# Attention: steps of three scores, three maxima and one weighing or sum, with the maxima in three single banks

### Which function is being tuned?

```python
# layer 0: x = x + attention(group_norm(x))
xn = (x - mu) * rsqrt(var + EPS) * gamma + beta
qkv = einsum('bchw,oc->bohw', xn, w_qkv).reshape(b, 3, HEADS, DIM_HEAD, n)
q, k, v = qkv[:, 0] * SCALE, qkv[:, 1], qkv[:, 2]
sim = einsum('bhci,bhcj->bhij', q, k)          # 4096 x 4096 for each head
attn = softmax(sim, axis=-1)
out = einsum('bhij,bhcj->bhic', attn, v)
y = einsum('bchw,oc->bohw', out, w_out) + b_out
# layer 1: x = x + conv1(group_norm(x)): offsets by a 3x3 convolution, a bilinear
# gather of 9 taps for each pixel, a 1x1 product over channels and taps, group norm
```

### What does the change do?

A step is now three scores, not a tile: up to three jobs stand between and behind the scores, in three single banks used in rotation, and one block closes the step, a weighing or a sum (a second one when it is overdue by 6 scores). `quarter` turns a tile number into a step number. A weighing is due 5 scores after its tile's last score, a group's sum 16 scores after (before: two and four tiles). VectorE reads one bank at a time and follows the same steps; the taking of sums, the division, the projection and the statistics get new places. The work itself is the same.

```diff
-DIRECT, SUM_LAG, WEIGH_LAG = 2, 4, 2
+DIRECT, SUM_LAG, WEIGH_LAG, OVERDUE = 2, 16, 5, 6
...
-TAKE_AT, DIV_AT, DIV_PARTS = 3, 4, 4
-DIVIDE_GROUP, PROJECT_AT = 2, 13
+TAKE_AT, DIV_AT, DIV_PARTS = 4, 6, 4
+DIVIDE_GROUP, PROJECT_AT = 3, 16
...
+        SCORES = HEADS * ALL
+        AT_ONCE = len(SB)
+        QUARTERS = -(-SCORES // AT_ONCE)
+
+        def quarter(at):
+
+            return -(-HEADS * at // AT_ONCE)
+
+        LAST = quarter(ALL + STATS_AT) + 1
+
+        def max_due(q):
+
+            early, here = HEADS * (JT - LEAD), min(AT_ONCE * (q + 1), SCORES)
+            done = MAX_UNITS * here // early if here < early else MAX_UNITS + UNITS_A_TILE * (here - early) // HEADS
             return min(done, MAX_UNITS * (CHUNKS - 1))
...
+            order, here, turn, made = [], [[] for _ in range(LAST)], 0, 0
+
+            def put(q, kind, i):
                 nonlocal turn
-                order.append((kind, i, (AB if wide else AB[:1]) if turn == 0 else (C_BANK,)))
-                here[at].append(len(order) - 1)
-                turn = 1 - turn
-
-            for at in range(ALL + PROJECT_AT + 1):
-                k, jt = divmod(at, JT)
-                while at < ALL and made < max_due(at):
-                    left = MAX_UNITS - made % MAX_UNITS
-                    take = 2 if turn == 0 and left > 1 else 1
-                    put(at, "max", (made, take), take == 2)
-                    made += take
-                if k < CHUNKS - 1 and jt == NEG_AT:
+                order.append((kind, i, JOB_BANKS[turn:turn + 1]))
+                here[q].append(len(order) - 1)
+                turn = (turn + 1) % len(JOB_BANKS)
+
+            negs = [quarter(k * JT + NEG_AT) for k in range(CHUNKS - 1)]
+            projects = [quarter((k + 1) * JT + PROJECT_AT) for k in range(CHUNKS)]
+            for q in range(LAST):
+                while q < QUARTERS and made < max_due(q):
+                    put(q, "max", made)
+                    made += 1
+                if q in negs:
                     for h in range(HEADS):
-                        put(at, "neg", (k + 1, h))
-                if at >= JT and jt == PROJECT_AT:
+                        put(q, "neg", (negs.index(q) + 1, h))
+                if q in projects:
                     for o in range(CC):
-                        put(at, "project", (k - 1, o))
+                        put(q, "project", (projects.index(q), o))
...
-        AB, C_BANK = (2, 3), 7
+        JOB_BANKS = (2, 3, 7)
...
+        def plan_blocks():
+
+            due = [(HEADS * (at + 1) + WEIGH_LAG, 0, "weigh", at) for at in range(ALL)]
+            for k in range(CHUNKS):
+                due += [(HEADS * (k * JT + SUMG * (g + 1)) + SUM_LAG, 1, "group", (k, g)) for g in range(GROUPS)]
+                due += [(HEADS * (k + 1) * JT + WEIGH_LAG, 1 + j, "tile", (k, j)) for j in range(JT - DIRECT, JT)]
+            due.sort(key=lambda b: b[:2])
+            order, here = [], [[] for _ in range(LAST)]
+            for q in range(QUARTERS + 1):
+                now = AT_ONCE * (q + 1)
+                while due and (q == QUARTERS or due[0][0] <= now and (not here[q] or due[0][0] + OVERDUE <= now)):
+                    _, _, kind, i = due.pop(0)
+                    if kind == "weigh":
+                        here[q].append((kind, i))
+                    else:
+                        order.append((i[0], kind, i[1]))
+                        here[q].append(("sum", len(order) - 1))
...
+        weighed_in = [next(q for q in range(LAST) if ("weigh", (k + 1) * JT - 1) in blocks_at[q]) for k in range(CHUNKS)]
...
-                                nc.vector.reduce_max(flat[:, m:m + take],
-                                                     ps[:, at_banks[0]:at_banks[0] + take, :], AX.X).then_inc(mx_read, 1)
-                                if m + take == MAX_UNITS:
+                                nc.vector.reduce_max(flat[:, m:m + 1], bank, AX.X).then_inc(mx_read, 1)
+                                if m + 1 == MAX_UNITS:
...
-                    for at in range(ALL + STATS_AT + 1):
-                        k, jt = divmod(at, JT)
-                        if k and jt == WEIGH_LAG:
-                            take_weighed(k - 1)
-                        if at < len(jobs_at):
-                            do_jobs(at)
-                        if k and 0 <= jt - DIV_AT < DIV_PARTS:
-                            invert(k - 1, jt - DIV_AT)
-                        if k and jt == STATS_AT:
-                            x1_stats(k - 1)
+                    inverts = {quarter((k + 1) * JT + DIV_AT + part): (k, part)
+                               for k in range(CHUNKS) for part in range(DIV_PARTS)}
+                    stats = {quarter((k + 1) * JT + STATS_AT): k for k in range(CHUNKS)}
+                    for q in range(LAST):
+                        if q - 1 in weighed_in:
+                            take_weighed(weighed_in.index(q - 1))
+                        do_jobs(q)
+                        if q in inverts:
+                            invert(*inverts[q])
+                        if q in stats:
+                            x1_stats(stats[q])
...
                     def weigh(at):
                         k, jt = divmod(at, JT)
+                        pe.wait_ge(exp_done, HEADS * (at + 1))
                         if k and jt == 0:
...
+                    def blocks(q):
+                        for kind, i in blocks_at[q]:
+                            if kind == "weigh":
+                                weigh(i)
+                            else:
+                                sum_keys(i)
...
-                    for at in range(ALL):
-                        todo = jobs_at[at][:]
-                        for h in range(HEADS):
-                            scores(at, h)
-                            for n in todo[:(len(todo) + HEADS - 1 - h) // (HEADS - h)]:
-                                job(n)
-                            todo = todo[(len(todo) + HEADS - 1 - h) // (HEADS - h):]
-                            if h == 1:
-                                column_work(at)
-                    for at in range(ALL, ALL + PROJECT_AT + 1):
-                        if at < len(sums_at):
-                            column_work(at)
-                        for n in jobs_at[at]:
+                    for q in range(QUARTERS):
+                        todo = jobs_at[q]
+                        three = range(AT_ONCE * q, min(AT_ONCE * (q + 1), SCORES))
+                        for i, u in enumerate(three):
+                            if i < AT_ONCE - 1:
+                                for n in todo[i:i + 1]:
+                                    job(n)
+                            scores(u)
+                        for n in todo[min(len(three), AT_ONCE - 1):]:
+                            job(n)
+                        blocks(q)
+                    for q in range(QUARTERS, LAST):
+                        blocks(q)
+                        for n in jobs_at[q]:
                             job(n)
```

More of the change, by code:

```diff
@@ L316, in build @@
         ALL = CHUNKS * JT
-        def max_due(at):
-            early = JT - LEAD
-            done = MAX_UNITS * (at + 1) // early if at < early else MAX_UNITS + UNITS_A_TILE * (at + 1 - early)
+        SCORES = HEADS * ALL
[7 more added lines that the diff above has]
+            done = MAX_UNITS * here // early if here < early else MAX_UNITS + UNITS_A_TILE * (here - early) // HEADS
@@ L322, in max_due @@
             return min(done, MAX_UNITS * (CHUNKS - 1))
         def plan_jobs():
-            order, here, turn, made = [], [[] for _ in range(ALL + PROJECT_AT + 1)], 0, 0
-            def put(at, kind, i, wide=False):
+            order, here, turn, made = [], [[] for _ in range(LAST)], 0, 0
+            def put(q, kind, i):
                 nonlocal turn
-                order.append((kind, i, (AB if wide else AB[:1]) if turn == 0 else (C_BANK,)))
-                here[at].append(len(order) - 1)
-                turn = 1 - turn
@@ L360, in last_max @@
         def last_max(c):
[L361 to L375, removed]
+            return max(n for n, job in enumerate(jobs) if job[0] == "max" and job[1] // MAX_UNITS == c - 1)
+        def plan_blocks():
[14 more added lines that the diff above has]
+                        here[q].append(("sum", len(order) - 1))
             return order, here
-        sums, sums_at = sum_plan()
+        sums, blocks_at = plan_blocks()
         sums_to = [max(n for n, s in enumerate(sums) if s[0] == k) + 1 for k in range(CHUNKS)]
+        weighed_in = [next(q for q in range(LAST) if ("weigh", (k + 1) * JT - 1) in blocks_at[q]) for k in range(CHUNKS)]
         def attend():
@@ L480, in invert, with do_jobs @@
                             ins.then_inc(inverse_ready, 1)
-                    def do_jobs(at):
-                        for n in jobs_at[at]:
+                    def do_jobs(q):
+                        for n in jobs_at[q]:
```

(30 more changed lines are left out.)

### What does the profiler show before the change?

How to read it: one execution, slowest core, us unless ns; L and a number is a source line. 1 busy time by engine, 2 the same in 40 slices (tenths; PEclk the granted TensorE clock), 3 DMA queues, 4 the chain that set the end, 5 groups by cost and what they waited for, 6 DMA issues and landing times. The chain is left out here.

```text
span 1644.1 us, 16698 instructions; the slowest of 8 cores (1626.3 to 1644.1 us)
## 1 busy us (share of the span) xinstructions
PE 1145.5 (70%) x6144; PEld 388.9 (24%) x6144; DVE 1047.1 (64%) x1238; ACT 848.8 (52%) x1510; POOL 1107.2 (67%) x519
## 2 busy tenths in 40 slices
PE   2677999999999999999999998858748634000011
PEld 1342222222222222222222221115514212000000
DVE  4447877777777777777778730031636626996666
ACT  1355666766776676666667677711414314221213
POOL 0030776886886886886878889913581875888882
PEclk9888999999999999999999999979878757555555
DMA  8370000000000000000000000007899998765553
GB/s 244 87 150 20 1 1 11 1 1 11 1 1 10 1 1 10 1 0 11 1 1 1 1 1 1 0 1 196 234 298 279 310 263 231 248 179 159 167 159 114
DMA packets 118912, 140.09 MB, mean 85 GB/s; under 512 B 11732, under 2 KB 97838, under 8 KB 117550
## 3 DMA queue, kind: packets, MB, share of 16 engines
q0 software_dynamic: 23040, 75.52, 15.7%
q1 hardware_dynamic: 94494, 62.98, 14.2%
q10 hardware_dynamic: 1296, 0.53, 0.1%
HBM read 92.55 MB, written 46.45 MB: 85 GB/s over the span
## 5 line engine op out<-in xcount | busy, mean ns | idle before, releaser
L494 DVE TENSOR_REDUCE mx<-ps 128x2 f32<-128x1024 f32 (+1 forms) x601 | 554.2, 948 | 174.1 <-PE ps L592 163.7
L536 PE MATMUL ps<-queries,kk 99*128 99x512 f16 x1024 | 339.9, 385 | 20.9 <-ACT probs L460 3.9
L592 PE MATMUL ps<-kk,queries 96*128 96x512 f16 x896 | 294.0, 384 | 41.8 <-DVE mx L494 34.6
L460 ACT ACTIVATE wide<-ps,escale 128x512 f32<-128x512 f32 x344 | 215.8, 687 | 95.8 <-PE ps L536 95.5
L460 ACT ACTIVATE probs<-ps,escale 128x512 f32<-128x512 f32 x344 | 216.0, 688 | 93.1 <-PE ps L536 92.4
L1047 POOL DMA_INDIRECT wide<-tap_tables,widx x144 | 169.3, 1175 | 131.1 <-DMA tap_tables<-spare 45.8
L460 ACT ACTIVATE spare<-ps,escale 128x512 f32<-128x512 f32 x336 | 210.6, 687 | 88.2 <-PE ps L536 87.7
L967 PE MATMUL ps<-wc,kk 128*128 128x128 f32 (+2 forms) x528 | 162.2, 466 | 93.0 <-issue 78.7
L434 POOL TENSOR_TENSOR wide<-wide,spare 128x2048 f32<-128x2048 f32 x45 | 203.9, 4530 | 17.9 <-ACT spare L460 13.4
L434 POOL TENSOR_TENSOR wide<-wide 128x2048 f32<-128x2048 f32 x40 | 181.2, 4530 | 44.2 <-ACT wide L460 40.6
L536 PEld LDWEIGHTS ps<-queries,kk 99*128 99x128 f16 x1024 | 91.6, 97 | 358.6 <-ACT wide L460 79.2
(11 more groups left out here) (162 smaller groups left out, 1359.5 us busy)
## 6 DMA issues: line engine op xcount, KB each, us to landing
tap_tables<-spare SPq DMA_DIRECT2D x98, 256.0 KB
tap_tables<-spare SPq DMA_DIRECT2D x66, 192.0 KB
wide<-in_x SPq DMA_DIRECT2D x4, 1024.0 KB, 12.3
x<-in_x SPq DMA_DIRECT2D x2, 2048.0 KB
qk_parts<-spare SPq DMA_DIRECT2D x16, 256.0 KB
queries<-qk_parts SPq DMA_DIRECT2D x24, 128.0 KB, 2.8
wide<-tap_tables,widx POOLq DMA_INDIRECT x144
out<-kk SPq DMA_DIRECT2D x8, 256.0 KB, 2.2
```

What stands on the lines that cost most here:

```text
L460: nc.scalar.activation(probs[at % RING][:, h, :], SB[u % len(SB)], ACT.Exp, scale=escale[:, :]).then_inc(exp_done, 1)
L494: nc.vector.reduce_max(flat[:, m:m + take], ps[:, at_banks[0]:at_banks[0] + take, :], AX.X).then_inc(mx_read, 1)
L536: nc.tensor.matmul(SB[u % len(SB)], kst[0:ROWS, h, jt * P:(jt + 1) * P], qbuf[k % QBUFS][0:ROWS, h, :], start=True, stop=True).then_inc(s_ ...
L592: ins = nc.tensor.matmul(banks[at_banks[b]], qbuf[c % QBUFS][0:3 * DH, h, t * P:(t + 1) * P], kst[0:3 * DH, h, j * NC:(j + 1) * NC], start ...
```

### How fast was the old version?

| | before |
|---|---|
| median of 3 runs (lowest to highest) | 1647.95 us (1642.59 to 1650.25) |
| profiled execution, slowest core's span | 1645.87 us, 1644.1 us |
| TensorE busy, share of the span | 1145.5 us, 70% |
| GpSimd busy | 1107.2 us, 67% |
| VectorE busy | 1047.1 us, 64% |
| ScalarE busy | 848.8 us, 52% |
| VectorE, all reductions of maxima (601) | 554.2 us |
| ScalarE, one exponential of 128 x 512 | 0.687 us |
| GpSimd, one addition of 128 x 2048 | 4.53 us |

### What happened to the run time?

Run time went down by 3.7%.

The changed kernel took 1587.33 us (median of 4 runs, 1583.65 to 1689.61) beside 1646.86 us for the kernel before in the same session: a ratio of 0.9632, with a 95% interval of 0.9596 to 0.9669. Ratios here leave out runs in the chip's slower state, such as the one of 1689.61 us, in which one die had a lower clock. The profiled execution took 1585.21 us, on its slowest core (core 3) 1583.4 us.

The account below looks back on a forecast made before the run. TensorE's instruction order was taken to set the pace: chunks falling from 115.5 to 105.5 us save about 69 us over 219 of 256 tiles, less some 6 for chunk ends and the first chunk, giving 1585 us, range 1568 to 1620.

Parts of the forecast that it names:

- The late tile: Tile before the change: eight products and an entry due in 1.8 us took 2.68, its pair of maxima 0.86 late.
- the burst of work for VectorE in a tile: Kernel before: VectorE has work and time enough, but four maxima a tile come in bursts; a pair's reduction lasts 1.22 us.
- that step of the argument: Step after: 2.37 us; VectorE needs at most 2.05, ScalarE about 1.85, so neither should hold TensorE.
- The forecast of 10 us a chunk: Attention: a chunk falls from 115.5 to 105.5 us over 219 of 256 tiles, saving about 69 us.
- chunk ends: Attention: some 6 us taken off the saving for chunk ends and the first chunk's denser maxima together.
- to stay as it is: Last chunk, without maxima: goes by GpSimd's additions, so no change in its time.
- The feared loss: Sums alone hold TensorE's order up at every group, ScalarE stalls: 118 us a chunk, about 1665 us; slower given 0.05.

### Why was the prediction right?

**The cause.** The kernel before lost most of this time in TensorE's waits for VectorE to give back banks of maxima, and the change removed those waits. The granted clock of TensorE, 1.00 in both from 440 to 760 us, had no part in it. With the order of the kernel before kept and VectorE reading only half of each bank, a chunk of 32 key tiles (measured between VectorE's copies of the weighed values) fell from 115.55 to 108.47 us; the change itself brought 107.63. TensorE's matmuls of maxima waited 28 times for VectorE in 320 us before, and not once after. That the profile puts only 12.6 us on those 28 waits is because a product counts as busy to its modelled end, 0.38 us, though the next could start 0.22 us after it. With those 0.16 us added to the 0.45 that it shows for each, the 28 waits are 0.61 us each by when the product could have started, 17 us in 2.77 chunks, 6.2 a chunk. Over five chunks of the slowest core, all that maxima started later than 0.217 us after the product before them comes to 7.9 us a chunk before and 0.0 after. Late scores, which wait for ScalarE's exponentials, fell from 2.5 to 0.5. These are 9.9 us a chunk, of which 7.9 were gained. As an estimate, the other 2 went to the sums: some 11 of them a chunk now stand alone, with an entry and a block of 1.09 us, where before a sum came right after a weighing and added 0.87.

**The late tile was misread.** The prediction took a tile of the kernel before as eight products, due in 1.8 us, and put a pair of maxima in it 0.86 us late. The tile has nine, five of them maxima, so about 2.07 us were due of the 2.68, and the pair was 0.61 us late (615.69 in place of 615.08 us). The direction stands, the size doesn't. What was overlooked with it is where such pairs stand. Filled with a pair and a single bank in turn, the tiles of the kernel before carried five, three and four maxima. In the five chunks, each of the 50 tiles with five had a maximum over 0.5 us late and no other tile had. In such a tile VectorE's three reductions took 3.15 us, and its nine products, entry and weighing need about 3.07.

**Which part did it: either, and both even out the maxima.** The prediction argued from the pair, both banks of which come free only at the end of 1.22 us, and from the burst of work for VectorE in a tile, and did not separate them. Single banks with the old order of scores and weighings gave 108.15 us a chunk and 1591.75 us in all; the new steps with the old pair and single gave 108.80 and 1592.03. So the pair, with the maxima spread evenly, costs no more than 1.2 us in a steady chunk. What the single banks do by themselves isn't shown, as that kernel also had four maxima in every tile in place of five, three and four. The two gains don't add: alone they shorten the attention by 52.3 and 52.4 us, together by 63.3. The Trainium skill, Perfetto Trace Analysis, section Matmuls, advises that independent groups of matmuls rotate through different PSUM banks, so that reading one overlaps the next group's matmuls. The run with single banks in the old order agrees in direction, with 7.4 us a chunk less, for banks and evenness together; the run with the new steps and the old pair took 6.8 us less with no change of banks.

**What bounds it now: TensorE's issue.** The step was forecast at six products, an entry and a block, 2.37 us with neither VectorE nor ScalarE holding it. It measured 2.41. In the changed kernel, halving VectorE's reads took 0.4 us off a chunk; halving the columns of the weighings took 8.5 off it, and 66 us off the kernel. So that step of the argument held. That kernel leaves out half of the weighings' columns and shows only what they cost.

**The chunk was sized 2.1 us too small.** It was forecast at 105.5 us and took 107.6. Products stand 0.22 us apart, and the sum had counted six at 0.213: 2.41 x 42.7 is 102.9 us, not 101.2. The other 0.4 us is not traced.

**Where the rest of the gain lay was wrong.** The forecast of 10 us a chunk over the tiles with maxima, less 6 us for chunk ends and for the first chunk's denser maxima, made 63 us; the attention lost 63.3 us, but not there. The five full periods gave 7.9 us each, 39.6 in all. The first stretch, up to the first copy of weighed values, gave 15.5 us, where less than the average had been put. Its maxima are denser, 149 in the first 32 tiles of the kernel before, with up to six in a tile, and late maxima took 19.6 us of it before and 2.7 after: more waits, so more to win. It is also where either half of the change leaves more: with only the single banks this stretch took 130.2 us, with only the new steps 128.8, with both 124.1, and late maxima took 11.5, 8.1 and 2.7 us. There the tiles with single banks still hold four or five maxima, some steps with the pair hold five, and the steps of the changed kernel three or four. No run separates density from the pair there. The last two chunks gave 8.2 us: the last one, which was to stay as it is, went from 94.1 to 90.8 us, and some 2 us were given back behind it. So the total was met partly by luck: the gain of a chunk was put too high, and that of the first stretch too low.

**The feared loss did not come.** Sums standing alone, with GpSimd's additions late for them, were to bring 118 us a chunk. TensorE's matmuls of sums had no idle time ahead of them in the steady chunks.

**Nothing was given back later.** From the last division on, the convolution with its gather took the same on the mean of the eight cores, 558 us before and 559 after. Single cores vary by 20 us there, so the kernel's time resolves the parts of the change less well than the attention's does: the kernel with only the single banks is 11 us longer in the attention, and in all 4 us by the medians or 8 by the ratios.

### What carries over to other kernels?

When two engines pass banks back and forth and both have time to spare, look at when a bank is asked for again against when it is given back, and count the requests in each stretch of the order: a generator that fills by pairs can make them uneven where the average looks fine. An even order cured most of the wait here even with the coarse hand-over kept; what finer hand-overs do without it was not tried. To learn whether a wait is the cause, make the waited-for engine faster by leaving out work and keep every order as it is; to learn what bounds the result, shorten the work of one engine at a time. Read the matmul's own wait, not the weight load's, and count by when an instruction could have started rather than sum the profile's idle time.

### What did the runs show of the hardware?

- Float16 products of 512 columns, alternating between scores and maxima with a weight load each, start 0.22 us apart at a granted clock of 1.00 (605.92 to 607.02 us, five intervals, 1.10 us). The Trainium skill, TensorE: Matmul & The Clock Gate, section Back-to-back issue gap, gives N / 2.4 + 2.5 ns for an isolated product on a warm engine, which is 216 ns for 512 columns as an estimate, and about 131 ns for a stream of weight loads and products of that size. This stream ran at the first figure, 220 ns, and not at the second.
- VectorE's maximum over one bank takes 0.68 us alone, but three in a row end after 1.89 us, 0.63 each; over 256 columns it takes 0.42 us, over a pair of banks 1.22 us. So single banks cost VectorE little more than a pair: 0.63 against 0.61 us a bank.
- A weighing that stands alone holds TensorE for 1.00 us, one of 256 columns for 0.57 us: halving its columns saves 0.43 us, so some 0.14 us of a block does not depend on its columns, as an estimate from these two sizes.
